# First expert layer: each of its two experts for a token, by sorted tiles

**Profile.** How to read it: one execution, slowest core, us unless ns; L and a number is a source line. 1 busy time by engine, 2 the same in 40 slices (tenths; PEclk the granted TensorE clock), 3 DMA queues, 4 the chain that set the end, 5 groups by cost and what they waited for, 6 DMA issues and landing times. The chain is left out here.

```text
span 2716.7 us, 37432 instructions
## 1 busy us (share of the span) xinstructions
PE 2602.8 (96%) x13249; PEld 1550.6 (57%) x13249; DVE 1439.8 (53%) x3344; ACT 1059.6 (39%) x2587; POOL 915.0 (34%) x957
## 2 busy tenths in 40 slices
PE   7999998999999899999999999999999899899998
PEld 4565655534343448758658658656556567544456
DVE  7466565477776343243243233555755577555545
ACT  4767675344444111121121111265656455212122
POOL 3656564287777022103103002465645300000000
PEclk9999999899999899999999999999999999999997
DMA  4000000000000510000000010242423100300000
GB/s 156 1 1 1 1 1 20 12 13 13 13 13 5 174 59 1 1 0 1 0 1 1 0 42 1 91 121 92 123 83 107 34 1 1 128 0 3 3 11 26
DMA packets 82622, 91.94 MB, mean 34 GB/s; under 512 B 14982, under 2 KB 66063, under 8 KB 82312
## 3 DMA queue, kind: packets, MB, share of 16 engines
q1 hardware_dynamic: 82120, 89.04, 10.5%
q0 software_dynamic: 320, 0.52, 0.1%
HBM read 83.19 MB, written 2.14 MB: 31 GB/s over the span
## 5 line engine op out<-in xcount | busy, mean ns | idle before, releaser
L1015 POOL TENSOR_TENSOR cb_sc<-cb_toep,cb_mk 128x128 f32<-128x128 f32 (+3 forms) x256 | 215.7, 871 | 188.1 <-ACT cb_pr L1053 177.1
L1015 POOL TENSOR_TENSOR cb_bias<-cb_bias,cb_mk 128x128 f32<-128x128 f32 (+3 forms) x256 | 215.0, 870 | 145.8 <-DMA cb_bias<-in_fside_16xSxS 145.7
L1654 DVE TENSOR_REDUCE gb_bmax<-PS 128x8 f32<-128x512 f32 x256 | 164.3, 684 | 88.0 <-PE PS L1432 87.7
L399 PE MATMUL PS<-ident,cb_pr 128*128 128x128 f32 x1280 | 198.2, 284 | 4.0 <-ACT cb_pr L1053 2.3
L3307 POOL TENSOR_TENSOR eb_S<-ff_h 128x1024 f32<-128x1024 f32 x16 | 37.7, 2353 | 466.3 <-PE PS L2227 466.3
L700 DVE CUSTOM_DVE_ANT_0 cb_sc<-PS,cb_sc,cb_sneg 128x128 f32<-128x128 f32 (+3 forms) x256 | 129.8, 546 | 122.0 <-PE PS L389 118.6
L399 PEld LDWEIGHTS PS<-ident,cb_pr 128*128 128x128 f32 x1280 | 135.0, 141 | 96.1 <-issue 81.9
L1813 ACT ACTIVATE gb_pt<-PS 128x512 f32<-128x512 f32 x256 | 139.3, 596 | 111.1 <-PE PS L1439 106.0
L1432 PE MATMUL PS<-gb_ks,gb_qs 32*128 32x512 f32 x512 | 171.7, 670 | 8.7 <-DVE gb_bmax L1654 6.8
L1059 ACT ACTIVATE cb_pt<-PS 128x128 f32<-128x128 f32 (+3 forms) x448 | 163.4, 414 | 38.0 <-PE PS L399 37.6
L700 DVE CUSTOM_DVE_ANT_0 cb_bias<-PS,cb_bias,cb_sneg 128x128 f32<-128x128 f32 (+3 forms) x256 | 129.2, 546 | 90.1 <-PE PS L389 89.2
(11 more groups left out here) (562 smaller groups left out, 5094.9 us busy)
## 6 DMA issues: line engine op xcount, KB each, us to landing
cb_bias<-in_fside_16xSxS SPq DMA_DIRECT2D x64, 256.0 KB, 2.9
cb_bias<-in_fside_16xSxS SPq DMA_DIRECT2D x64, 192.0 KB, 2.5
ff_h<-in_L_ffn_h_w SPq DMA_DIRECT2D x2, 4096.0 KB, 22.2
cb_bias<-in_fside_16xSxS SPq DMA_DIRECT2D x64, 128.0 KB, 2.2
cb_toep<-rel_table SPq DMA_DIRECT2D x8, 512.0 KB, 6.8
cb_bias<-in_fside_16xSxS SPq DMA_DIRECT2D x64, 64.0 KB, 2.2
ff_w<-in_L_ffn_w_w SPq DMA_DIRECT2D x3, 1024.0 KB, 7.6
gb_ks<-ga_room SPq DMA_DIRECT2D x64, 32.0 KB, 2.0
```

The costliest lines, as they stand in the source:

```text
L399: ins = pe.transpose(PS[:, bank, j * P:j * P + P], pr[:, v % 2, e, j * P:j * P + P], ident)
L1015: ins = pool.tensor_tensor(biases(v, e), turned(h, n) if L0 else biases(v, e), mk[:, b % 2, packed(t):packed(t) + n], ALU.add)
L1654: dve.tensor_reduce(bmax[:, n % 2, t, g + e, 0:NB], PS[:, bank + e, :].rearrange("p (n k) -> p n k", k=64), AX.X, ALU.max)\
```

**Old kernel.**

| | before |
|---|---|
| median of 3 runs | 2720.07 us (2715.5 to 2722.83) |
| profiled execution, its own time | 2718.77 us |
| its span in the profile | 2716.7 us |
| TensorE busy | 2602.8 us, 96% |
| VectorE busy | 1439.8 us, 53% |
| ScalarE busy | 1059.6 us, 39% |
| GpSimd busy | 915.0 us, 34% |
| mean granted TensorE clock | 0.979 of full speed |
| DMA | 91.94 MB, mean 34 GB/s |

**Task.**

```python
x = hidden_states.reshape(-1, h)                      # 2048 tokens, h = 256
logits = (x @ wt.T + repeat(g @ wg.T)) / 2            # E = 8 experts
scores = softmax(logits)
topk_w, topk_idx = top_k(scores, 2)
topk_w = topk_w / (topk_w.sum(-1) + 1e-20)
gp = leaky(einsum('th,ehm->etm', x, w_gate))          # m = 128
up = einsum('th,ehm->etm', x, w_up)
y_all = einsum('etm,emh->eth', gp * up, w_down)
y = (y_all[topk_idx, t] * topk_w).sum(1)              # two of the eight are used
p = leaky(x @ sw_gate) * (x @ sw_up) @ sw_down        # shared experts, 256 wide
y = y + p
...
x = x + ffn(y)        # silu(y w1) * (y w2), gelu(. h1), gelu(. h2), . w3; 1024 wide
```

**Change tried.** A new function takes the place of the old one for layer 0. All four batches' transposes and logits come first. The two choices of all 2048 tokens are then made at once on VectorE. Ranks within each expert come from a product with a triangle and one with ones. Each expert's list is rounded up to whole tiles of 128 rows, at most 2 x 16 + 7 = 39 tiles. One-hot products in bf16 turn the slots into a list of token rows; GpSimd gathers those rows tile by tile from a copy of x in HBM by indirect transfers. A tile is transposed, multiplied by its expert's gate and up together (256 columns), by down (256 columns), and stored to HBM; the expert's place in SBUF is read into a TensorE register from a table that the chip computed. The shared experts of batches 0 to 2 stand ahead of the tiles, those of batch 3 behind them. Then each token's two result rows are gathered, weighted and added to the shared experts' result, batch by batch; batches 1 to 3 are combined during the first network's w1 and w2 products. The four networks then follow one another. h2's weights are loaded after the third batch's combination, since its room is used for the lists.

```diff
--- before.py
+++ after.py
@@ -132,11 +132,10 @@
     if layer == 0:
         w = {"wq": sb("wq", [P, DC, INNER]), "wkv": sb("wkv", [P, DC, 2 * DH]), "wo": sb("wo", [P, MC, D])}
     else:
-        room = {"gate": sb("gate", [P, DC, NX, EW]), "up": sb("up", [P, DC, NX, EW]), "down": sb("down", [P, NX, D])}
-        flat = {n: room[n][:, :, :, :].rearrange("p c e m -> p (c e m)") for n in ("gate", "up")}
-        down = room["down"][:, :, :].rearrange("p e d -> p (e d)")
+        room = sb("room", [P, 3 * NX * D])
+        gate, up, down = (room[:, n * NX * D:(n + 1) * NX * D] for n in range(3))
         cut = lambda x, lo, n, rows: x[:, lo:lo + n].rearrange("p (r k) -> p r k", r=rows)
-        w = {"room": room, "wq": cut(flat["gate"], 0, DC * INNER, DC), "wo": cut(flat["up"], 0, MC * D, MC),
+        w = {"room": room, "wq": cut(gate, 0, DC * INNER, DC), "wo": cut(up, 0, MC * D, MC),
              "wkv": cut(down, 0, DC * 2 * DH, DC),
              "mv": sb("mv", [P, B * NT, 2]), "rstd": sb("rstd", [P, B * NT]), "ve": sb("ve", [P, B * NT]),
              "st": sb("st", [P, NT, 6]),
@@ -2039,6 +2038,980 @@
+TOKENS = B * S
+NJ = B * NT
+TILES = 2 * NJ + NE - 1
+PAIRS = (TILES + 1) // 2
+WROW = 3 * D
+ROUTE = 2 * P + NJ + NE * NE + 1 + 2 * NJ
+XG = 8
+YS = 4
+YG = 2 * NT
...
+def first_experts(nc, env, later):
...
...
+        p_of = lambda b: (T2[:, :, :], T4[:, :, :], p2, yr[:, 3 * NT:4 * NT, :])[b]
...
+        turned, logit, pair_x, pair_in, pair_h, pair_y, turned_y, routing = (
+            Turns(sm, uses, k) for k in ((0, 1, 6, 7), (4, 5), (0, 1), (2, 3), (4, 5), (6, 7), (6, 7), (6, 7)))
+        gates, ups, ya, yb, mixed = (Turns(sm, uses, k) for k in ((2, 3), (4, 5), (0,), (1,), (7,)))
...
+            def tensor_program(pe):
...
+                def into(b, e):
+                    if b == 0 and e == 0:
+                        pe.wait_ge(sm["mo_shared"], 16 * 5)
+                    for ring, name in ((gates, "gate"), (ups, "up")):
+                        bank = ring.put(pe, (name, b, e))
+                        for c in range(DC):
+                            ins = pe.matmul(PS[:, bank, :], sw[name][:, c, e, :], x_of(b)[:, c, :], start=(c == 0),
+                                            stop=(c == DC - 1))
+                        ins.then_inc(ring.filled((name, b, e)), 1)
...
+                def down(b):
+                    for k, ring in enumerate((ya, yb)):
+                        bank = ring.put(pe, ("p", b))
+                        for e in range(2):
+                            if k == 0:
+                                ups.wait_emptied(pe, ("up", b, e))
+                        for t in (2 * k, 2 * k + 1):
+                            for e in range(2):
+                                ins = pe.matmul(PS[:, bank, (t % 2) * D:(t % 2) * D + D], hx(b, e)[:, t * P:t * P + P],
+                                                sw["down"][:, e, :], start=(e == 0), stop=(e == 1))
+                        ins.then_inc(ring.filled(("p", b)), 1)
...
+                def ranks():
+                    bank = routing.put(pe, "ranks")
+                    pe.wait_ge(sm["mo_sums"], 1)
+                    pe.matmul(PS[:, bank, 0:(NJ + 1) * NE], ones, flat(A2[:, ZJ - 1:ZJ + NJ, :]), start=True, stop=False)
+                    pe.matmul(PS[:, bank, 0:NJ * NE], tri, flat(A0[:, ZJ:ZJ + NJ, :]), start=False,
+                              stop=True).then_inc(routing.filled("ranks"), 1)
...
+                def rows_of_slots():
+                    bank = routing.put(pe, "rows")
+                    for k in range(2 * NJ):
+                        if k in (0, NJ):
+                            pe.wait_ge(sm["mo_hot"], 1 + k // NJ)
+                        ins = pe.matmul(PS[:, bank, 0:2 * TILES], L[:, k, :], flat(Hd[:, k]), start=(k == 0), stop=(k == 2 * NJ - 1))
+                    ins.then_inc(routing.filled("rows"), 1)
...
+                def turn_rows(i):
+                    bank = pair_x.put(pe, ("x", i))
+                    for n in pair(i):
+                        k = 2 * i + n
+                        pe.wait_ge(dyn[f"xg_in{k % XG}"], 16 * (k // XG + 1))
+                        for c in range(DC):
+                            ins = pe.transpose(PS[:, bank, (n * DC + c) * P:(n * DC + c) * P + P], xg[:, k % XG, c * P:c * P + P],
+                                               ident)
+                    ins.then_inc(pair_x.filled(("x", i)), 1)
...
+                def expert_of(i):
+                    for n in pair(i):
+                        k = 2 * i + n
+                        experts[k] = pe.value_load(tile_at[0:1, k:k + 1], min_val=0, max_val=(NE - 1) * WROW)
...
+                def pair_into(i):
+                    bank = pair_in.put(pe, ("in", i))
+                    pair_x.wait_emptied(pe, ("x", i))
+                    for n in pair(i):
+                        for c in range(DC):
+                            ins = pe.matmul(PS[:, bank, n * D:n * D + D], xq[:, i % 2, n, c, :],
+                                            room[:, bass.ds(experts[2 * i + n] + c * D, D)], start=(c == 0), stop=(c == DC - 1))
+                    ins.then_inc(pair_in.filled(("in", i)), 1)
...
+                def turn_hidden(i):
+                    bank = pair_h.put(pe, ("h", i))
+                    pair_in.wait_emptied(pe, ("in", i))
+                    for n in pair(i):
+                        ins = pe.transpose(PS[:, bank, n * P:n * P + P], ht[:, i % 2, n, :], ident)
+                    ins.then_inc(pair_h.filled(("h", i)), 1)
...
+                def pair_out(i):
+                    bank = pair_y.put(pe, ("y", i))
+                    pair_h.wait_emptied(pe, ("h", i))
+                    for n in pair(i):
+                        ins = pe.matmul(PS[:, bank, n * D:n * D + D], hT[:, i % 2, n, :],
+                                        room[:, bass.ds(experts[2 * i + n] + DC * D, D)], start=True, stop=True)
+                    ins.then_inc(pair_y.filled(("y", i)), 1)
...
+                def turn_y(b):
+                    pe.wait_ge(sm["mo_y"], b + 1)
+                    for c in range(DC):
+                        bank = turned_y.put(pe, (b, c))
+                        for t in range(NT):
+                            ins = pe.transpose(PS[:, bank, t * P:t * P + P], yr[:, b * NT + t, c * P:c * P + P], ident)
+                        ins.then_inc(turned_y.filled((b, c)), 1)
...
+                turn_x(0, 0)
+                turn_x(0, 1)
+                cond_logits()
+                turn_x(1, 0)
+                turn_x(1, 1)
+                logits(0)
+                turn_x(2, 0)
+                turn_x(2, 1)
+                logits(1)
+                turn_x(3, 0)
+                turn_x(3, 1)
+                logits(2)
+                logits(3)
+                into(0, 0)
+                into(0, 1)
+                into(1, 0)
+                down(0)
+                ranks()
+                into(1, 1)
+                into(2, 0)
+                down(1)
+                into(2, 1)
+                rows_of_slots()
+                down(2)
+                pe.wait_ge(sm["mo_tiles"], 1)
+                expert_of(0)
+                pe.wait_ge(sm["mo_routed"], 16 * 5)
+                turn_rows(0)
+                for i in range(PAIRS + 2):
+                    if i + 1 < PAIRS:
+                        turn_rows(i + 1)
+                    if i < PAIRS:
+                        pair_into(i)
+                    if i + 1 < PAIRS:
+                        expert_of(i + 1)
+                    if 1 <= i <= PAIRS:
+                        turn_hidden(i - 1)
+                    if i >= 2:
+                        pair_out(i - 2)
+                into(3, 0)
+                into(3, 1)
+                down(3)
+                turn_y(0)
+                for b in range(B):
+                    feed_forward(b)
+            def vector_program(dve):
...
+                def sums():
+                    at = lambda x, back: x[:, ZJ - back:ZJ - back + NJ, :]
+                    link(dve.tensor_tensor(at(A0, 0), s1, s2, ALU.add))
+                    link(dve.tensor_tensor(at(A1, 0), at(A0, 0), at(A0, 1), ALU.add))
+                    link(dve.tensor_tensor(at(A2, 0), at(A1, 0), at(A1, 2), ALU.add))
+                    link(dve.tensor_tensor(at(A1, 0), at(A2, 0), at(A2, 4), ALU.add))
+                    dve.tensor_tensor(at(A2, 0), at(A1, 0), at(A1, 8), ALU.add).then_inc(sm["mo_sums"], 1)
...
+                def hot_tiles():
+                    link(dve.tensor_tensor(Hq, iota[:, 0:TILES].unsqueeze(1).to_broadcast([P, 2 * NJ, TILES]),
+                                           hi[:, :].unsqueeze(2).to_broadcast([P, 2 * NJ, TILES]), ALU.is_equal))
+                    dve.tensor_scalar(Hd[:, :, 0, :], Hq, own, None, ALU.mult)
+                    link(dve.tensor_tensor(Hd[:, :, 1, :], Hq, column.unsqueeze(2).to_broadcast([P, 2 * NJ, TILES]), ALU.mult))
...
+                def hot_slots(k):
```

(183 more changed lines are left out.)

546 lines of the change are left out of this document (added).

**Forecast.** TensorE was taken to bound the old expert phase, its passes following almost without gap. Removing 115 us (about 237 to 122) and giving back 54 sums to -61 us: 2660 us predicted, between 2626 and 2702.

**Outcome.**

| | before | after |
|---|---|---|
| median of 4 runs | 2717.78 us (2714.68 to 2722.83) | 2647.07 us (2641.13 to 2652.06) |
| span of the profiled execution | 2716.7 us | 2650.2 us |
| mean granted TensorE clock | 0.979 | 0.967 |
| TensorE busy | 2602.8 us | 2507.8 us |
| DMA | 91.94 MB | 108.52 MB |

What follows compares the result with a forecast made beforehand.

Steps and rivals of the forecast that it cites:

- old expert phases: Before the change: four batches, steady one 59.1 us, first slower, last without the next one's transposes, about 237 us.
- the new one's TensorE work: After the change: shared experts 42 us, 39 tiles 63 us, transposes, logits, list products and turning y 17 us; 122 us.
- What was given back: Costs the change adds, all on the path: routing, addresses, end of tiles, first network, clock and start; 54 us.
- Routing: Before the tiles: small VectorE operations end behind the shared experts, with the first gather's landing; about 7 us idle.
- Register loads and dynamic addresses: Within the tiles: loading registers and using dynamic addresses costs 13 us.
- The end of the tiles: Behind the tiles: store, eight gathers and first combination, minus batch 3's shared experts, cost 10 us.
- The first network: Batches 1 to 3 share eight gather buffers; combinations precede needed gated rows, so the first 27.6 us of w1/w2 stretch by 20.
- The clock at the start: A lower clock and the start together cost 4 us.
- The way to slower: A 128-row gather costs 3 us, not 1; tiles take 120 us, 32 gathers 100, kernel near 2760; slower 0.06.

**Why the prediction was right.**

The forecast was 2660 us, a gain of 60 us; measured were 2647.07 us, a gain of 70.7 (ratio 0.9737, 0.971 to 0.9764).

**The main cause.** The old kernel put all 512 tokens of a batch through all eight experts, and in that phase TensorE's passes were the path. One expert cost 5.8 us per batch, eight experts over four batches 185 us. The new kernel runs only the two experts chosen for each token, rounded up to 39 tiles of 128 rows at 1.62 us each, 63 us. With the old kernel's gate and up products halved and nothing else changed, the kernel took 2654.86 us, 62.5 us less for 69 us of passes taken away; with seven of the 39 tiles left out, the new kernel took 2630.53 us, 13 us less by the ratios for 11.4 us of passes. So passes count nearly in full on both sides.

**What was removed.** The prediction put the old expert phases at 237 us and the new one's TensorE work at 122, 115 us less. The trace gives 248.5 for the old phases, because the first batch, with the opening transposes and a slow clock (granted clock 0.50 from 925 to 930 us), took 73 us, where the steady 59 had been taken with a small addition. This under-estimate, some 11 us, is what the prediction's sum missed.

**What was given back.** The prediction's total was 54 us. With its own 122 us for the new work, 126 us were removed and the stage gained 73, so 53 us were given back; the parts below make 50 of them, and most were sized otherwise:
- Routing, predicted 7 us of waiting: TensorE waited 3.3 us for the first gathers and 1.5 us within the shared experts, 4.8 us. The shared experts of three batches covered the rest of a chain that runs from the last logits at 937.4 us to the first gather at 971.1.
- Register loads and dynamic addresses, predicted 13 us: nothing. A pair of tiles takes 3.25 us, its passes alone; with constant expert numbers in the program the kernel took 2646.69 us, the same.
- The end of the tiles, predicted 10 us: 9.1, of which 7.5 before y (the combined rows) can be turned. The shared experts of batch 3 are hidden there: without them the kernel took 2648.5 us and the wait grew to 18.7 us. In a kernel whose first network was already mended (2626.01 us, below), loading h1 and w3 after the first combination brought the wait from 7.4 to 4.8 us.
- The first network, predicted 20 us: 28 (from 138.5 to 167.5 us, less 0.9 for turning the next y), in 17.9 us of waits and 10 of passes at a lower clock (granted clock 0.50 from 1065 to 1070 us, 0.61 from 1098 to 1128). The prediction had gathers waiting for buffers that combinations free, and combinations ahead of the gated rows (silu of y w1 times y w2) that TensorE needs, so that the w1/w2 products stretch by 20 us. That mechanism is there, but it stretched them by 9.6 us only, from 28.0 to 37.6, 5.3 of it a wait. The other 18.4 us lie in h1's first products behind, where the prediction had no wait at all. There TensorE waited 8.7 us for a matrix sum that GpSimd makes only after batch 3's late gathers, and 4.0 us for one of VectorE, whose additions of two SBUF tiles had taken 2.5 us instead of 0.48 beside GpSimd's sums. With GpSimd's sums held back until the additions were done, the kernel took 2645.41 us, no gain: VectorE's own matrix sums then met them and took 4.43 and 2.71 us instead of 0.69. With gather places of their own for batches 1 and 2 and batch 3 moved into the second network as well, it took 2626.01 us, 20 us faster than the changed kernel beside it, and 2.2 us of waits were left of the 17.9. With the h1 and w3 loads later and GpSimd's first sums ahead of batch 2's gathers as well, it took 2611.1 us and the first network had no wait left.
- The clock at the start, predicted with the start as 4 us: the granted clock was 0.5, 1.2 GHz, from about 924 to 941 us, which costs 17 x 0.5 = 8.5 us against full speed.

**The way to slower.** The prediction named a gather of 3 us as what would make the kernel slower. It costs 1.25 us of GpSimd. With every gather of the tiles issued twice, 2.5 us a tile, the tiles ran at GpSimd's pace and the kernel took 2680.96 us, still faster than before; a gather of 3 us, the combinations' too, was not run.

So the mechanism was right where the gain comes from, and the closeness of the total is in part luck: 13 us for addresses that cost nothing offset about 12 us too little for the first network and the clock. The old first batch was the rest.

**What to carry to other kernels.**

Where TensorE's passes are the path, routed work is worth its passes, padding tiles included, and a loop over tiles whose expert sits in a register cost no more here than one with constants, its passes filling the time. Give what comes after the sort the same care: gathers need places that no later step has to free, work that needs no gathered rows can stand in their latency, and a combination belongs behind the point where its rows have surely landed, not ahead of work that another engine needs. Two engines' SBUF work placed at the same time has to be checked for operations that suddenly take several times as long.

**What the runs showed that was not expected.**

- An indirect gather of 128 rows of 1 KB occupies GpSimd for 0.95 us and follows the one before by 1.25; the one of 63 rows in the kernel before took 0.97. So the cost does not go by the rows. The two move about the same bytes (0.13 MB each), so whether it goes by the instruction or by the bytes is not shown.
- VectorE's operations with both tensors in SBUF stretched to the length of GpSimd's sums beside them: five additions 12.45 us instead of 2.4; sums of 0.69 us took 4.45 and 2.72. Operations with one input in PSUM kept their time (0.70 us). The Trainium skill, "SBUF — State Buffer", Who interferes with whom, says that a VectorE instruction with two SBUF inputs contends with a GpSimd instruction that reads SBUF, and the trace agrees for both operations, the additions (SCALAR_TENSOR_TENSOR) and the sums (TENSOR_TENSOR).
- Putting the wide products ahead moved the half-speed stretch behind the next narrow ones, whether transfers ran at 358 GB/s or at 79. The time lost to the low clock up to 950 us hardly changed: about 8.5 us at full speed in both kernels.
